# A second phase laid out anew: MLP by 256 tokens, a split down product, and one 64-wide sinkhorn chain

## The chip, the cores and the metric

The kernel runs on one core of a Trainium2 chip. The metric is the device time of one launch in microseconds, the median of several runs; lower is better. The engines are TensorE (PE), VectorE (DVE), ScalarE (ACT), GpSimd (POOL) and SyncE (SP, which issues DMAs).

## The reference, cut to what matters

2,048 tokens of 512 features pass two layers. The first is a Mamba block with an MLP behind it; the second mixes four streams of 128 features by a 4x4 matrix per token, which 50 rounds of a sinkhorn normalisation make.

```python
def _L0_attn_ref(...):
    h = res + mamba2(rmsnorm(hidden_states, ln1_w), ...)
    h2 = rmsnorm(h, ln2_w)
    mlp = silu(h2 @ gate_w.T) * (h2 @ up_w.T) @ down_w.T     # 512 -> 1792 -> 512
    return h + mlp

def _L0_ffn_ref(x, ...):                                     # per token: 4 streams of 128
    logits = rms_norm(x) @ W.T                               # 16 + 4 + 4 per token
    H_res = sinkhorn_log(H_res_logits)                       # 50 x (rows, then columns)
    H_pre, H_post = softmax(H_pre_logits), softmax(H_post_logits)
    H_res = (1 - g) * I + g * H_res
    y = einsum('btnc,btn->btc', x_streams, H_pre) @ W_branch
    x_mixed = einsum('btij,btjc->btic', H_res, x_streams)
    return x_mixed + einsum('btc,btn->btnc', y, H_post)

x = x + layernorm(_L0_attn_ref(layernorm(x), ...))
x = x + layernorm(_L0_ffn_ref(layernorm(x), ...))
```

## The kernel before

A first phase runs the Mamba block over eight tiles of 256 tokens and leaves h and the normalised, transposed h2 in HBM. The second phase, which the change rewrites, runs the MLP over four tiles of 512 tokens, in 14 steps j of 128 hidden features each. A step has 12 matmuls for gate and 12 for up (both operands split into a high and a low fp32r part, three products per 128 input features) and four plain fp32 matmuls for down. The stream mixing ("mhc") of tile m-1 is placed in the steps of tile m: norms in j = 0 and 1, logits in j = 2, x_pre in j = 4, the sinkhorn from j = 2 to 11, mixing from j = 11. The sinkhorn is two chains of 32 columns whose operations alternate. The mixing of the last tile has no MLP beside it and runs behind the last one.

Of the kernel before, what the change touches and what calls it, by code (L numbers as in the profile page):

```python
# [15 lines left out]

# [9 lines left out]
P = 128  # L26
# [10 lines left out]
TB = 512  # L37
CB = TB // P
NB = TOK // TB
# [51 lines left out]
def mamba_mlp_mhc(nc, x, w_in, w_dt, conv_w, conv_b, w_out, gate_w, up_w, down_w, ln_w,  # L91
# [6 lines left out]
    x_b = x.rearrange("(m t p) d -> m p t d", t=CB, p=P)  # L98
    out_b = out.rearrange("(m t p) d -> m p t d", t=CB, p=P)
    h_scr_b = h_scr.rearrange("(m u) p t d -> m u p t d", u=2)  # L100
    h2t_scr_b = h2t_scr.rearrange("(m u) p k q -> m u p k q", u=2)

    with ExitStack() as whole:
# [17 lines left out]
        halfc = sb(whole, "halfc", [P, CB])  # L121
        idle = sb(whole, "idle", [P, 1])
        epsc = sb(whole, "epsc", [P, CB])
        epsm = sb(whole, "epsm", [P, CB])
# [3 lines left out]
        h2_in = sem("h2t_loaded")  # L128
# [3 lines left out]
        with ExitStack() as st:  # L132


            with nc.sbuf_tensor("h2_raw", [P, KD, TB], F32) as h2_raw:
                pass
# [126 lines left out]
            with nc.Block() as block:  # L263

                @block.sync
                def _(sp):
# [35 lines left out]
                    for uu in range(2):  # L302
                        sp.dma_start(h2_raw[:, :, uu * TA:uu * TA + TA],
                                     h2t_scr_b[0, uu]).then_inc(h2_in, 16)
# [793 lines left out]
        with ExitStack() as st:  # L1098
            sb(st, "h2_raw_place", [P, KD, TB])
# [3 lines left out]
            h2_hi = sb(st, "h2_hi", [P, KD, TB], F32R)  # L1103
            h2_lo = sb(st, "h2_lo", [P, KD, TB], F32R)
            hm = sb(st, "hm", [P, CB, D])
            x1 = sb(st, "x1", [P, CB, D])
            xn = sb(st, "xn", [P, CB, D])
            th = sb(st, "th", [P, TB])
            glu = sb(st, "glu", [P, 2, TB])
            tr = sb(st, "tr", [P, D])  # L1110
            prod = tr
            mix = sb(st, "mix", [P, CB, D])
# [3 lines left out]
            eye = sb(st, "eye", [P, 4, 2, 4])  # L1116
            b6 = sb(st, "b6", [P, CB, 6])
            bm = sb(st, "bm", [P, CB, 2])
            bv = sb(st, "bv", [P, CB])
            br = sb(st, "br", [P, CB])  # L1120
            bq = sb(st, "bq", [P, CB])
            bx = sb(st, "bx", [P, CB])
            f6 = sb(st, "f6", [P, CB, 6])
            fm = sb(st, "fm", [P, CB, 2])
            fv = sb(st, "fv", [P, CB])
            fr = sb(st, "fr", [P, CB])
            fs = sb(st, "fs", [P, CB])
            lg = sb(st, "lg", [P, CB, NLOG])
            sm = sb(st, "sm", [P, CB, 8])
            smx = sb(st, "smx", [P, CB, 2])  # L1130

            zl = sb(st, "zl", [P, 2, 4, 2, 4])
            ze = sb(st, "ze", [P, 2, 4, 2, 4])
            pm = sb(st, "pm", [P, 2, 4, 2, 4])
            rowv = sb(st, "rowv", [P, 2, 4, 2])
            colv = sb(st, "colv", [P, 2, 2, 4])

            b_gate, b_up = banks[0], banks[1]
            b_down = banks[2:6]
            b_tr, b_lg = banks[6], banks[7]  # L1140

            k_in = sem("b_constants_loaded")
            UP_LOADS = [(0, 1), (1, 2), (2, 4), (4, 8), (8, NJ)]
            DOWN_LOADS = [(0, 2), (2, NJ)]
            ur_in = [sem(f"up_load{i}_done") for i in range(len(UP_LOADS))]
            dn_in = [sem(f"down_load{i}_done") for i in range(len(DOWN_LOADS))]
            up_h = sem("up_hi_ready")
            up_l = sem("up_lo_ready")
            b_su = sem("b_setup_steps")
            hm_in = sem("h_loaded")  # L1150
            xb_in = [sem(f"x_part{t}_loaded") for t in range(CB)]
# [5 lines left out]
            glu_ready = sem("glu_ready")  # L1157
            down_done = sem("down_product_done")
            mo_ready = sem("mlp_output_ready")
            c_step = sem("mhc_vector_steps")  # L1160
# [3 lines left out]
            x1_ready = sem("x1_ready")  # L1164
            mom_x = sem("x1_moments_ready")
# [4 lines left out]
            lg_done = sem("logits_done")  # L1170
            sm_in = sem("softmax_inputs_ready")
            sm_exp = sem("softmax_exps_ready")
            z_in = sem("sinkhorn_inputs_ready")
            z_exp = sem("sinkhorn_exps_ready")
            xp_ready = sem("x_pre_ready")
            xpt_done = sem("x_pre_transposed")
            xpt_ready = sem("x_pre_transpose_copied")
            br_done = sem("branch_product_done")
            mom_f = sem("mix_moments_ready")
            lnf = sem("mix_scale_ready")  # L1180
            fin_n = sem("mix_normalized")
            fin = sem("tile_output_ready")
            hres_ready = sem("stream_mixers_ready")
            ym_ready = sem("branch_share_ready")
            pool_mix = sem("gpsimd_mixing_steps")
            prod_ready = sem("mixing_products_ready")
            b_out = sem("outputs_stored")

            with nc.Block() as block:

                @block.sync
                def _(sp):
                    def load_h2(m):
                        sp.wait_ge(hl_ready, m * KD)
                        for uu in range(2):
                            sp.dma_start(h2_raw[:, :, uu * TA:uu * TA + TA],
                                         at_tile(h2t_scr_b[:, uu], m)).then_inc(h2_in, 16)

                    def load_hm(m):
                        if not (isinstance(m, int) and m == 0):  # L1200
                            sp.wait_ge(x1_ready, m * CB)
                        for uu in range(2):
                            sp.dma_start(hm[:, 2 * uu:2 * uu + 2, :], at_tile(h_scr_b[:, uu], m))\
                                .then_inc(hm_in, 16)

                    def load_x(m, t):
                        sp.dma_start(x1[:, t, :], at_tile(x_b[:, :, t], m)).then_inc(xb_in[t], 16)

                    def store(m, nxt):
                        for t in range(CB):  # L1210
                            sp.wait_ge(fin, m * CB + t + 1)
                            sp.dma_start(at_tile(out_b[:, :, t], m), mix[:, t, :]).then_inc(b_out, 16)
                            if nxt:
                                load_x(m + 1, t)

                    def load_up(i):
                        j0, j1 = UP_LOADS[i]
                        sp.dma_start(up_raw[:, j0:j1, :], up_w[:, j0:j1, :]).then_inc(ur_in[i], 16)

                    def load_down(i):  # L1220
                        j0, j1 = DOWN_LOADS[i]
                        sp.dma_start(down_sb[:, j0:j1, :], down_w[:, j0:j1, :]).then_inc(dn_in[i], 16)

                    for i in range(3):
                        load_up(i)
                    load_down(0)
                    load_up(3)
                    load_down(1)
                    load_up(4)
                    sp.dma_start(wlog[:, :, :], w_logit).then_inc(k_in, 16)  # L1230
                    sp.dma_start(wbr[:, :], w_branch).then_inc(k_in, 16)
                    load_hm(0)
                    for t in range(CB):
                        load_x(0, t)
                    load_h2(1)
                    with sp.Fori(1, NB - 1) as m:
                        load_hm(m)
                        load_h2(m + 1)
                        store(m - 1, True)
                    load_hm(NB - 1)  # L1240
                    store(NB - 2, True)
                    store(NB - 1, False)
                    sp.wait_ge(b_out, 16 * TOK // P)

                @block.gpsimd
                def _(pool):
                    g = nc.gpsimd

                    def out_scale(m):
                        pool.wait_ge(mom_b, m * CB + CB)  # L1250
                        g.tensor_tensor(bv[:, :], bm[:, :, 1], epsc[:, :], ALU.add).then_inc(lnb, 1)
                        pool.wait_ge(lnb, m * 2 + 1)
                        g.tensor_tensor(br[:, :], bv[:, :], halfc[:, :], ALU.pow).then_inc(lnb, 1)

                    def x1_add(m):
                        for t in range(CB):
                            pool.wait_ge(xb_in[t], m * 16 + 16)
                            pool.wait_ge(nb_ready, m * CB + t + 1)
                            g.tensor_tensor(x1[:, t, :], x1[:, t, :], hm[:, t, :], ALU.add).then_inc(x1_ready, 1)  # L1259

                    def x1_scales(m):
                        s = Steps(pool, lnx, 6)
                        s.begin(m)
                        pool.wait_ge(mom_x, m * CB + CB)
                        s.done(g.tensor_tensor(bv[:, :], bm[:, :, 1], epsc[:, :], ALU.add))
                        s.wait()
                        s.done(g.tensor_tensor(br[:, :], bv[:, :], halfc[:, :], ALU.pow))
                        s.wait()
                        s.done(g.tensor_tensor(bq[:, :], br[:, :], br[:, :], ALU.mult))
# [7 lines left out]

                    def pool_mixing(m):

                        t = CB - 1  # L1280
                        s = Steps(pool, pool_mix, 8)
                        s.begin(m)
                        pool.wait_ge(hres_ready, m * 2 + 2)
# [655 lines left out]
```

## Time and profile before

| | |
|---|---|
| median of 3 runs | 1022.14 us (1016.92 to 1022.78) |
| profiled execution | 1019.85 us, span 1018.1 us |
| PE busy | 823.8 us (81%) |
| PE weight loads | 606.5 us (60%) |
| DVE busy | 777.6 us (76%) |
| ACT busy | 293.1 us (29%) |
| POOL busy | 198.1 us (19%) |

The span is cut into 40 equal slices of 25.45 us; each digit is the busy share of a slice in tenths. The last row is the TensorE clock that was granted, in tenths of full speed. The second phase's first matmul starts at 335.17 us, in slice 14.

```
PE   2899999999999984899999999989999899999541000
DVE  5788788798876311116699994994999994999949998
ACT  4445565555664301111221021120022110111004
POOL 3113222222212000003000353000480001440006
PEclk9999999999998899999999999999999999955555
```

### The profile page before, as it was taken

To read this page: it belongs to the slowest core of one execution; us is meant where nothing else is said; L and a number is where in the kernel's file an instruction comes from. 1 tells how busy PE (TensorE), PEld (TensorE's weight loads), DVE (VectorE), ACT (ScalarE), POOL (GpSimd) and SP (SyncE) were. 2 spreads that over 40 slices of the span, in tenths; PEclk is the share of its full clock that TensorE was granted. 3 is DMA by queue.
4 is the path that set the end of the run, shared out by engine and by line. 5 is a ranking of instruction groups with operands and counts; after the bars stand their busy time and mean duration, and the time that the engine had idled before them with its cause. 6 is when DMAs were issued, how large, how long until landed. Compare 5 with 4: busy or idle time off the path is not lost.

```text
span 1018.1 us, 13911 instructions
## 1 busy us (share of the span) xinstructions
PE 823.8 (81%) x3840; PEld 606.5 (60%) x3840; DVE 777.6 (76%) x3715; ACT 293.1 (29%) x677; POOL 198.1 (19%) x287
## 2 busy tenths in 40 slices
PE   2899999999984899999999989999899999541000
PEld 2778787787863666666676656676557666331000
DVE  5788788798876311116699994999994999949998
ACT  4445565555664301111221021120022110111004
POOL 3113222222212000003000353000480001440006
PEclk9999999999998899999999999999999999955555
DMA  8001011101102820002000022000030000110001
GB/s 345 8 22 63 22 43 62 41 21 41 42 27 77 342 97 0 1 1 83 1 1 2 1 73 92 0 1 0 0 122 2 1 1 0 35 48 0 1 1 41
DMA packets 17404, 44.82 MB, mean 44 GB/s; under 512 B 2240, under 2 KB 6464, under 8 KB 16704
## 3 DMA queue, kind: packets, MB, share of 16 engines
q1 hardware_dynamic: 17344, 44.21, 11.9%
q14 instruction: 45, 0.37, 0.1%
q8 instruction: 15, 0.25, 0.1%
HBM read 31.62 MB, written 12.58 MB: 43 GB/s over the span
## 4 chain that ended last, share of the span: by engine, by line
DVE 28%; issue 21%; PE 11%; POOL 6%; ACT 1%; POOLq 0%; DVEq 0%; ACTq 0%
PE bank L1776 6%; DVE mix L1682 4%; DVE colv L1634 4%; DVE colv L1635 4%; DVE rowv L1629 3%; DVE pm L1630 3%; DVE rowv L1628 3%; DVE pm L1636 3%; PE bank L1806 3%; PE bank L1835 2%; POOL mix L1326 1%; POOL x L1259 1%; DVE glu L1515 1%; PE bank L1823 1%; DVE mix L1661 1%
## 5 line engine op out<-in xcount | busy, mean ns | idle before, releaser
L1806 PE MATMUL bank<-down_sb,glu 128*128 128x512 f32 x448 | 200.7, 592 | 0.0
L1806 PEld LDWEIGHTS bank<-down_sb,glu 128*128 128x128 f32 x448 | 83.7, 189 | 85.3 <-issue 82.1
L1375 ACT ACTIVATE th<-bank 128x512 f32<-128x512 f32 x56 | 33.5, 597 | 338.1 <-PE bank L1776 297.1
L1515 DVE TENSOR_TENSOR glu<-th,bank 128x512 f32<-128x512 f32 x56 | 38.3, 685 | 120.1 <-PE bank L1776 98.4
L1776 PE MATMUL bank<-h_hi,gate_hi 128*128 128x512 f32 x224 | 109.2, 488 | 5.9 <-DVE h_lo L1482 5.4
L1776 PE MATMUL bank<-h_hi,up_hi 128*128 128x512 f32 x224 | 90.8, 406 | 13.0 <-DVE glu L1515 13.0
L960 PE MATMUL bank<-u_hi,win_hi 128*128 128x256 f32 x320 | 98.3, 307 | 3.5 <-ACT dt_h L464 3.5
L960 PE MATMUL bank<-u_lo,win_hi 128*128 128x256 f32 x320 | 90.6, 283 | 0.0
L960 PE MATMUL bank<-u_hi,win_lo 128*128 128x256 f32 x320 | 90.6, 283 | 0.0
L1776 PE MATMUL bank<-h_hi,gate_lo 128*128 128x512 f32 x224 | 89.3, 399 | 0.0
L1776 PE MATMUL bank<-h_lo,gate_hi 128*128 128x512 f32 x224 | 89.1, 398 | 0.0
L1776 PE MATMUL bank<-h_hi,up_lo 128*128 128x512 f32 x224 | 88.7, 396 | 0.0
L1776 PE MATMUL bank<-h_lo,up_hi 128*128 128x512 f32 x224 | 88.4, 395 | 0.0
L1682 DVE SCALAR_TENSOR_TENSOR mix<-xn,pm,mix 128x128 f32<-128x128 f32 x176 | 79.8, 528 | 0.1
L1290 POOL TENSOR_TENSOR tr<-xn,pm 128x512 f32<-128x512 f32 x12 | 12.6, 1051 | 288.2 <-DVE pm L1644 287.5
L677 DVE SCALAR_TENSOR_TENSOR xbc<-xraw,convw_sb,xbc 128x256 f32<-128x256 f32 x144 | 66.1, 482 | 1.8 <-ACT xbc L450 1.7
L960 PEld LDWEIGHTS bank<-u_hi,win_hi 128*128 128x128 f32 x320 | 61.2, 191 | 8.9 <-ACT dt_h L464 4.5
L1634 DVE TENSOR_REDUCE colv<-pm 128x8 f32<-128x32 f32 x400 | 65.2, 204 | 0.0
L960 PEld LDWEIGHTS bank<-u_hi,win_lo 128*128 128x128 f32 x320 | 61.4, 192 | 4.1 <-issue 3.9
L1635 DVE RECIPROCAL colv<-colv 128x8 f32<-128x8 f32 x400 | 63.8, 201 | 0.0
L1629 DVE RECIPROCAL rowv<-rowv 128x8 f32<-128x8 f32 x392 | 61.9, 199 | 0.0
L1636 DVE SCALAR_TENSOR_TENSOR pm<-colv,pm 128x32 f32<-128x32 f32 x400 | 61.6, 191 | 0.0
(212 smaller groups left out, 1689.7 us busy)
## 6 DMA issues: line engine op xcount, KB each, us to landing
x_t<-in_x SPq DMA_DIRECT2D x8, 512.0 KB, 4.6
h_scr<-h SPq DMA_DIRECT2D x8, 512.0 KB, 2.6
h2t_scr<-h2t SPq DMA_DIRECT2D x8, 512.0 KB, 2.7
h_raw<-h2t_scr SPq DMA_DIRECT2D x8, 512.0 KB, 6.0
hm<-h_scr SPq DMA_DIRECT2D x8, 512.0 KB, 4.2
x<-in_x SPq DMA_DIRECT2D x16, 256.0 KB, 3.1
out<-mix SPq DMA_DIRECT2D x16, 256.0 KB, 2.0
gate_raw<-in_gate_w SPq DMA_DIRECT2D x1, 3584.0 KB, 18.6
```

Of the source, the lines that this page charges most:

```text
L677: s.done(v.scalar_tensor_tensor(xbc[:, q, ch, :], xraw[:, ch, tap:tap + TA], convw_sb[:, ch, tap:tap + 1], xbc[:, q, ch, :], ALU.mult, ALU ...
L960: ins = t_.matmul(bank[:, c * TA:c * TA + TA], wv[:, k, col:col + P], uv[:, k, :], start=(n == 0), stop=(n == 3 * KD - 1))
L1375: a.activation(th[:, :], b_gate[:, :], ACT.Silu).then_inc(th_ready, 1)
L1515: v.tensor_tensor(glu[:, j % 2, :], th[:, :], b_up[:, :], ALU.mult)\
L1628: both(lambda c: v.tensor_reduce(rowv[:, c, :, :], pm[:, c, :, :, :], AX.X, ALU.add))
L1629: both(lambda c: v.reciprocal(rowv[:, c, :, :], rowv[:, c, :, :]))
L1634: both(lambda c: v.tensor_reduce(colv[:, c, :, :], by_col(pm, c), AX.X, ALU.add))
L1635: both(lambda c: v.reciprocal(colv[:, c, :, :], colv[:, c, :, :]))
L1636: both(lambda c: v.scalar_tensor_tensor(flat_i(pm, c), col_b(c), 1.0 if last else SCALE_UP, flat_i(pm, c), ALU.mult, ALU.mult))
L1682: step(v.scalar_tensor_tensor(dst, xn[:, t, jj * P:jj * P + P], pm[:, t // 2, ii, t % 2, jj:jj + 1], dst, ALU.mult, ALU.add), wait=False)
L1776: ins = t_.matmul(bank[:, :], wv[:, j, k * P:k * P + P], hv[:, k, :], start=(n == 0), stop=(n == 3 * KD - 1))
L1806: ins = t_.matmul(b_down[t][:, :], glu[:, j % 2, t * P:t * P + P], down_sb[:, j, :], start=(j == 0), stop=(j == NJ - 1))
```

## The change

The MLP's tile is 256 tokens, so 8 tiles x 14 steps make 112 steps w in one unrolled list. A step's products have two buffers each, and TensorE issues the gate and up of step w+1 behind the down of step w-1. Down's weights and the GLU are split into high and low fp32r parts like gate and up; the low parts of down's weights are made once, written to HBM and read again by every tile through a ring of three slots. The stream mixing works on units of four blocks of 128 tokens. Unit c starts at step 28(c+1); its sinkhorn is one chain of 64 columns, of which VectorE takes 12 operations in every step, alternating with the other ("wide") operations of the step. GpSimd keeps only the small scale operations; ScalarE makes the products of two of the four mixing blocks, VectorE adds them. x1 and the normalised streams share one buffer (`xs`), from which the final addition gets x1 back by the scale `xri`. After step 111, 48 steps without MLP follow.

```diff
-TB = 512
-CB = TB // P
-NB = TOK // TB
+NI = NA * NJ
+UNIT = 4
+NU = TOK // P // UNIT
+QUOTA = 12
+RING = 3
+XS = 8
...
-            down_sb = sb(st, "down_sb", [P, NJ, D])
-            glu = sb(st, "glu", [P, 2, TB])
+            dn_hi = sb(st, "dn_hi", [P, NJ, D], F32R)
+            dn_lo, dn_raw = over_raw(st, "dn", [P, RING, D])
+            g_hi = sb(st, "g_hi", [P, 2, TA], F32R)
+            g_lo = sb(st, "g_lo", [P, 2, TA], F32R)
...
-            pm = sb(st, "pm", [P, 2, 4, 2, 4])
+            pm = sb(st, "pm", [P, 2, 4, UNIT, 4])
...
+            AFTER = 48
+            MIX_AT = 33
+            FINAL_AT = (37, 38, 41, 42)
+            NORM_AT = (36, 37, 40, 41)
+            def unit_start(c):
+                return NJ * 2 * (c + 1)
+            def tile_start(m):
+                return NJ * (m + 1)
...
+                    def next_down(i):
+                        s = i % RING
+                        if i < NJ:
+                            sp.wait_ge(dl_ready, i + 1)
+                            sp.dma_start(lo_scr[i], dn_lo[:, s, :].bitcast(F32)).then_inc(dl_out[s], 16)
+                        if i + RING < NI:
+                            sp.wait_ge(down_done, i + 1)
+                            if i < NJ:
+                                sp.wait_ge(dl_out[s], 16 * (i // RING + 1))
+                            load_down(i + RING)
...
-                    def x1_add(m):
-                        for t in range(CB):
-                            pool.wait_ge(xb_in[t], m * 16 + 16)
-                            pool.wait_ge(nb_ready, m * CB + t + 1)
-                            g.tensor_tensor(x1[:, t, :], x1[:, t, :], hm[:, t, :], ALU.add).then_inc(x1_ready, 1)
...
+                    def glu_high(i):
+                        q = i % 2
+                        act.wait_ge(glu_ready, i + 1)
+                        if i > 1:
+                            act.wait_ge(down_done, i - 1)
+                        a.copy(g_hi[:, q, :], th[:, q, :]).then_inc(gh_ready, 1)
...
+                    def products(b, n0, n1):
+                        c, k = divmod(b, UNIT)
+                        if n0 == 0:
+                            act.wait_ge(hres_ready, c + 1)
+                        for n in range(n0, n1):
+                            done = (b // 2) * 8 + n
+                            if done >= 2:
+                                act.wait_ge(mix_added, done - 1)
+                            jj, half = n // 2, n % 2
+                            for ii in (2 * half, 2 * half + 1):
+                                ins = a.activation(prod[:, ii * P:ii * P + P], xs[:, b % XS, jj * P:jj * P + P],
+                                                   ACT.Copy, scale=pm[:, c % 2, ii, k, jj:jj + 1])
+                            ins.then_inc(prod_ready, 1)
...
+                    def gate_up(i):
+                        q = i % 2
+                        dve.wait_ge(th_ready, i + 1)
+                        dve.wait_ge(up_done, i + 1)
+                        v.tensor_tensor(th[:, q, :], th[:, q, :], b_up[q][:, 0:TA], ALU.mult)\
+                            .then_inc(glu_ready, 1)
+                    def glu_low(i):
+                        q = i % 2
+                        dve.wait_ge(gh_ready, i + 1)
+                        if i > 1:
+                            dve.wait_ge(down_done, i - 1)
+                        v.tensor_tensor(g_lo[:, q, :], th[:, q, :], g_hi[:, q, :].bitcast(F32), ALU.subtract)\
+                            .then_inc(gl_ready, 1)
...
-                        both(lambda c: v.tensor_reduce(colv[:, c, :, :], by_col(pm, c), AX.X, ALU.add))
-                        both(lambda c: v.reciprocal(colv[:, c, :, :], colv[:, c, :, :]))
-                        both(lambda c: v.scalar_tensor_tensor(flat_i(pm, c), col_b(c), 1.0 if last else SCALE_UP,
-                                                              flat_i(pm, c), ALU.mult, ALU.mult))
...
+                            s.wait()
+                            s.done(v.tensor_reduce(colv[:, :, :], by_col(p4), AX.X, ALU.add))
+                            yield
+                            s.wait()
+                            s.done(v.reciprocal(colv[:, :, :], colv[:, :, :]))
+                            yield
+                            s.wait()
+                            s.done(v.scalar_tensor_tensor(flat_i(p4), col_b, 1.0 if n == SINK - 1 else SCALE_UP,
+                                                          flat_i(p4), ALU.mult, ALU.mult))
+                            yield
...
+                    def add_products(b):
+                        c, k = divmod(b, UNIT)
+                        dve.wait_ge(ini_ready, b // 2 + 1)
+                        for n in range(8):
+                            done = (b // 2) * 8 + n
+                            cols = slice(n % 2 * 2 * P, n % 2 * 2 * P + 2 * P)
+                            dve.wait_ge(prod_ready, done + 1)
+                            if n > 1:
+                                dve.wait_ge(mix_added, done - 1)
+                            v.tensor_tensor(mix[:, k, cols], mix[:, k, cols], prod[:, cols], ALU.add)\
+                                .then_inc(mix_added, 1)
+                            yield
+                        dve.wait_ge(mix_added, (b // 2) * 8 + 8)
+                        yield from mix_stats(b)
...
+                    def final(b):
+                        dve.wait_ge(fin_n, b + 1)
+                        v.scalar_tensor_tensor(mix[:, b % UNIT, :], xs[:, b % XS, :], xri[:, b:b + 1],
+                                               mix[:, b % UNIT, :], ALU.mult, ALU.add).then_inc(fin, 1)
+                        yield
...
+                    def wide(w):
+                        for m in range(NA):
+                            if w == tile_start(m):
+                                yield from mlp_out(m)
+                            if w == tile_start(m) + 2:
+                                yield from x1_sum(m)
+                            if w == tile_start(m) + 4:
+                                yield from streams(m)
+                        for c in range(NU):
+                            s, b = w - unit_start(c), c * UNIT
+                            if s == 8:
+                                yield from logits(c)
+                            if s in (10, 11):
+                                yield from x_pre(b + (s - 10) * 2)
+                                yield from x_pre(b + (s - 10) * 2 + 1)
+                            for k in (0, 2):
+                                at = MIX_AT + k * 2
+                                if s == at:
+                                    part[0] = mixing(b + k)
+                                    yield from islice(part[0], 12)
+                                if s == at + 1:
+                                    yield from part[0]
+                                if s == at + 2:
+                                    part[0] = add_products(b + k + 1)
+                                    yield from islice(part[0], 4)
+                                if s == at + 3:
+                                    yield from part[0]
+                            for k in range(UNIT):
+                                if s == FINAL_AT[k]:
+                                    yield from final(b + k)
...
+                    for w in range(NI + AFTER):
+                        for c in range(NU):
+                            if w == unit_start(c) + 9:
+                                chain = sinkhorn(c)
+                            if w == unit_start(c) + MIX_AT:
+                                for _ in chain:
+                                    pass
+                        quota = QUOTA
+                        if w < NI:
+                            gate_up(w)
+                            for _ in range(2):
+                                next(chain, None)
+                                quota -= 1
+                            glu_low(w)
...
+                        for _ in wide(w):
+                            if quota > 0:
+                                next(chain, None)
+                                quota -= 1
+                        for _ in range(quota):
+                            next(chain, None)
...
-                        for t in range(CB):
-                            ins = t_.matmul(b_down[t][:, :], glu[:, j % 2, t * P:t * P + P], down_sb[:, j, :],
-                                            start=(j == 0), stop=(j == NJ - 1))
...
+                        for t in range(CA):
+                            n = 0
+                            for gv, wv in ((g_hi, dn_hi[:, j, :]), (g_hi, dn_lo[:, i % RING, :]), (g_lo, dn_hi[:, j, :])):
+                                ins = t_.matmul(b_down[t][:, :], gv[:, q, t * P:t * P + P], wv,
+                                                start=(j == 0 and n == 0), stop=(j == NJ - 1 and n == 2))
+                                n += 1
...
+                    for w in range(NI + AFTER):
+                        if 0 < w <= NI:
+                            down(w - 1)
...
+                        if w + 1 < NI:
+                            gate(w + 1)
...
+                        if w + 1 < NI:
+                            up(w + 1)
```

## Rows read from the trace of the kernel before

**Rows 1.** Timeline, TensorE: start and length in us, operation, count; three matmul forms.
```profile
182.20 0.29 PE L960 MATMUL bank<-u_lo,win_hi 128*128 128x256 f32 x1
182.32 0.28 PE L960 MATMUL bank<-u_hi,win_hi 128*128 128x256 f32 x1
...
604.02 0.39 PE L1776 MATMUL bank<-h_hi,up_lo 128*128 128x512 f32 x1
604.25 0.39 PE L1776 MATMUL bank<-h_lo,up_hi 128*128 128x512 f32 x1
...
879.59 4.46 PE L1806 MATMUL bank<-down_sb,glu 128*128 128x512 f32 x10
```

**Rows 2.** Busy time by stretch, in one tile's steps: busy and instructions per engine, clock.
```profile
617.00:753.00 136.00, 128.91 (x489) 88.32 (x487) 121.33 (x740) 23.64 (x50) 26.60 (x37) 0.97 0.09 28
```

**Rows 3.** Timeline, VectorE, behind the MLP's end: two dependent operations before the last sinkhorn.
```profile
916.03 0.18 DVE L1615 TENSOR_REDUCE smx<-sm 128x8 f32<-128x32 f32 x1
916.25 0.20 DVE L1616 RECIPROCAL smx<-smx 128x8 f32<-128x8 f32 x1
```

More of the change, by code:

```diff
@@ L15 @@
 from contextlib import ExitStack
+from itertools import islice
 import concourse.bass as bass
@@ L1115, in mamba_mlp_mhc @@
             sg = sb(st, "sg", [P, 4])
[L1116 to L1127, printed above, removed]
@@ new lines, in mamba_mlp_mhc @@
+            NBLK = TOK // P
+            b6 = sb(st, "b6", [P, CA, 6])
+            bm = sb(st, "bm", [P, NBLK, 2])
+            bv = sb(st, "bv", [P, NBLK])
+            br = sb(st, "br", [P, NBLK])
+            x6 = sb(st, "x6", [P, CA, 6])
+            xm = sb(st, "xm", [P, NBLK, 2])
+            xv = sb(st, "xv", [P, NBLK])
+            xr = sb(st, "xr", [P, NBLK])
+            xq = sb(st, "xq", [P, NBLK])
+            xbx = sb(st, "xbx", [P, NBLK])
+            xri = sb(st, "xri", [P, NBLK])
@@ L1220, in load_down @@
                     def load_down(i):
[L1221 to L1225, printed above, removed]
+                        s = i % RING
+                        if i < NJ:
+                            sp.dma_start(dn_raw[:, s, :], down_w[:, i, :]).then_inc(dr_in[s], 16)
+                        else:
+                            sp.dma_start(dn_lo[:, s, :].bitcast(F32), lo_scr[i % NJ]).then_inc(dr_in[s], 16)
@@ L1245, in _ @@
+                    for t in range(UNIT):
+                        sp.wait_ge(b_out[t], 16 * NU)
                 @block.gpsimd
@@ L1465, in _ @@
-                    body(0, True, False, 0)
-                    with act.Fori(1, NB - 1) as m:
-                        body(m, True, True, m - 1)
-                    body(NB - 1, True, True, NB - 2)
-                    body(0, False, True, NB - 1)
+                    down_high(0)
+                    gate_silu(0)
+                    for w in range(NI + AFTER):
+                        if w < NI:
+                            glu_high(w)
+                        for m in range(NA):
+                            if w == tile_start(m) + 5:
+                                tr_copy(m * CA)
+                            if w == tile_start(m) + 6:
+                                tr_copy(m * CA + 1)
+                        for c in range(NU):
+                            s, b = w - unit_start(c), c * UNIT
+                            if 11 <= s < 11 + UNIT:
+                                xpre_copy(b + s - 11)
+                            for k in (1, 3):
+                                at = MIX_AT + (k - 1) * 2
+                                if s == at:
+                                    branch_share(b + k)
+                                if s == at + 2:
+                                    products(b + k, 2, 4)
+                                if s == at + 3:
+                                    products(b + k, 6, 8)
+                        if w + 1 < NI:
+                            gate_silu(w + 1)
+                        if w < NJ:
+                            if w + 2 < NJ:
+                                up_high(w + 2)
+                            if w + 1 < NJ:
+                                down_high(w + 1)
+                            if w == 5:
+                                h2_high(1)
+                        elif w < NI - NJ and w % NJ == 7:
+                            h2_high(w // NJ + 1)
+                        for c in range(NU):
+                            s, b = w - unit_start(c), c * UNIT
+                            if s == 8:
+                                softmax_exp(c)
+                                sink_exp(c)
+                            if 11 <= s < 11 + UNIT:
+                                branch_copy(b + s - 11)
+                            for k in (1, 3):
+                                at = MIX_AT + (k - 1) * 2
+                                if s == at + 1:
+                                    products(b + k, 0, 2)
+                                if s == at + 2:
+                                    products(b + k, 4, 6)
+                            for k in range(UNIT):
+                                if s == NORM_AT[k]:
+                                    mix_norm(b + k)
@@ new lines, in streams, with by_row @@
+                    def streams(m):
+                        dve.wait_ge(lnx, m * 7 + 2)
+                        for t in range(CA):
+                            b = m * CA + t
+                            v.tensor_scalar(xs[:, b % XS, :], xs[:, b % XS, :], xm[:, b, 0:1], xr[:, b:b + 1],
+                                            ALU.subtract, ALU.mult).then_inc(xn_ready, 1)
+                            yield
+                    def by_row(z):
+                        return z.rearrange("p i t j -> p (i t) j")
@@ new lines, in x_pre @@
+                    def x_pre(b):
+                        c, k = divmod(b, UNIT)
+                        s = Steps(dve, xp_step, 3)
+                        s.begin(b)
+                        dve.wait_ge(sm_ready, c + 1)
+                        if b >= UNIT and k % 2 == 0:
+                            dve.wait_ge(mx_step, ((b - UNIT) // 2 + 1) * 20)
+                        if b >= UNIT and k % 2 == 1:
+                            dve.wait_ge(ini_ready, (b - UNIT) // 2 + 1)
+                        dst = ybr[:, b % UNIT, :]
+                        for n4 in range(4):
+                            src, wgt = xs[:, b % XS, n4 * P:n4 * P + P], sm[:, c % 2, k, n4:n4 + 1]
+                            if n4 == 0:
+                                s.done(v.tensor_scalar(dst, src, wgt, None, ALU.mult))
+                            else:
+                                s.wait()
+                                ins = v.scalar_tensor_tensor(dst, src, wgt, dst, ALU.mult, ALU.add)
+                                if n4 < 3:
+                                    s.done(ins)
+                                else:
+                                    ins.then_inc(xp_ready, 1)
+                            yield
+                        s.end()
@@ new lines, in mix_stats, with mixing @@
+                    def mix_stats(b):
+                        if b > 0:
+                            dve.wait_ge(mom_f, b)
+                        v.bn_stats(f6[:, :], mix[:, b % UNIT, :]).then_inc(f_stats, 1)
+                        yield
+                        dve.wait_ge(f_stats, b + 1)
+                        v.memset(idle[:, :], 0.0)
+                        v.bn_aggr(fm[:, b, :], f6[:, :]).then_inc(mom_f, 1)
+                        yield
+                    def mixing(b):
+                        c, k = divmod(b, UNIT)
+                        s = Steps(dve, mx_step, 20)
+                        s.begin(b // 2)
+                        dve.wait_ge(hres_ready, c + 1)
+                        dve.wait_ge(yb_ready, b + 1)
+                        if b >= UNIT:
+                            dve.wait_ge(b_out[k], 16 * c)
+                        for ii in range(4):
+                            s.done(v.tensor_scalar(mix[:, k, ii * P:ii * P + P], ybr[:, b % UNIT, :],
+                                                   sm[:, c % 2, k, 4 + ii:5 + ii], None, ALU.mult))
+                            yield
+                        for jj in range(4):
+                            for ii in range(4):
+                                dst = mix[:, k, ii * P:ii * P + P]
+                                s.wait(3)
+                                s.done(v.scalar_tensor_tensor(dst, xs[:, b % XS, jj * P:jj * P + P],
+                                                              pm[:, c % 2, ii, k, jj:jj + 1], dst,
+                                                              ALU.mult, ALU.add))
+                                yield
+                        s.wait()
+                        s.end()
+                        yield from mix_stats(b)
@@ L1758, in _ @@
-                    body(0, True, False, 0)
-                    with dve.Fori(1, NB - 1) as m:
-                        body(m, True, True, m - 1)
-                    body(NB - 1, True, True, NB - 2)
-                    body(0, False, True, NB - 1)
+                    down_low(0)
+                    chain = iter(())
+                    for w in range(NI + AFTER):
+                        for c in range(NU):
+                            if w == unit_start(c) + 9:
[4 more added lines that the diff above has]
+                        quota = QUOTA
+                        if w < NI:
+                            gate_up(w)
[3 more added lines that the diff above has]
+                            glu_low(w)
+                        if w < NJ:
+                            if w + 2 < NJ:
+                                up_low(w + 2)
+                            if w + 1 < NJ:
+                                down_low(w + 1)
+                            if w == 3:
+                                setup()
+                            if w == 6:
+                                h2_low(1)
+                        elif w < NI - NJ and w % NJ == 8:
+                            h2_low(w // NJ + 1)
+                        for _ in wide(w):
[4 more added lines that the diff above has]
+                            next(chain, None)
@@ L1810, in stream_transpose, with gate @@
-                    def stream_transpose(c, t):
-                        i = c * CB + t
-                        last = isinstance(c, int) and c == NB - 1
-                        pe.wait_ge(xn_ready, i + 1)
-                        if last and t == 1:
-                            pe.wait_ge(glu_ready, NB * NJ)
-                        elif last and t >= 2:
-                            pe.wait_ge(xt_ready, i - 1)
-                        elif not (isinstance(c, int) and i == 0):
-                            pe.wait_ge(xt_ready, i)
-                        bank = b_up if last and t % 2 else b_tr
+                    def gate(i):
+                        if i % NJ == 0:
+                            pe.wait_ge(hl_ready, (i // NJ) * 2 + 2)
+                        if i > 1:
+                            pe.wait_ge(th_ready, i - 1)
+                        product(i, b_gate, gate_hi, gate_lo, gate_done)
@@ new lines, in up, with down @@
+                    def up(i):
+                        if i < NJ:
+                            pe.wait_ge(up_l, i + 1)
+                        if i > 1:
+                            pe.wait_ge(glu_ready, i - 1)
+                        product(i, b_up, up_hi, up_lo, up_done)
+                    def down(i):
+                        m, j = divmod(i, NJ)
+                        q = i % 2
+                        pe.wait_ge(gl_ready, i + 1)
+                        if j == 0 and m > 0:
+                            pe.wait_ge(mo_ready, m * CA)
+                        if m == 0:
+                            pe.wait_ge(dl_ready, i + 1)
+                        else:
+                            pe.wait_ge(dr_in[i % RING], 16 * (i // RING + 1))
+                        for t in range(CA):
+                            n = 0
+                            for gv, wv in ((g_hi, dn_hi[:, j, :]), (g_hi, dn_lo[:, i % RING, :]), (g_lo, dn_hi[:, j, :])):
+                                ins = t_.matmul(b_down[t][:, :], gv[:, q, t * P:t * P + P], wv,
+                                                start=(j == 0 and n == 0), stop=(j == NJ - 1 and n == 2))
+                                n += 1
+                        ins.then_inc(down_done, 1)
@@ new lines, in branch @@
+                    def branch(b):
+                        pe.wait_ge(xpt_ready, b + 1)
+                        t_.matmul(b_lg[:, BR0:BR0 + P], xpt[:, :], wbr[:, :], start=True, stop=True)\
+                            .then_inc(br_done, 1)
+                    gate(0)
+                    up(0)
+                    for w in range(NI + AFTER):
+                        if 0 < w <= NI:
+                            down(w - 1)
+                        for m in range(NA):
+                            if w == tile_start(m) + 5:
+                                stream_transpose(m * CA)
+                            if w == tile_start(m) + 6:
+                                stream_logits(m * CA)
+                                stream_transpose(m * CA + 1)
+                            if w == tile_start(m) + 7:
+                                stream_logits(m * CA + 1)
+                        for c in range(NU):
+                            s, b = w - unit_start(c), c * UNIT
+                            if 11 <= s < 11 + UNIT:
+                                branch_transpose(b + s - 11)
+                        if w + 1 < NI:
+                            gate(w + 1)
+                        for c in range(NU):
+                            s, b = w - unit_start(c), c * UNIT
+                            if 11 <= s < 11 + UNIT:
+                                branch(b + s - 11)
+                        if w + 1 < NI:
+                            up(w + 1)
```

899 lines of the change are left out of this document (356 added, 543 removed).

## The prediction

> Until 884 us TensorE bounds the second phase; behind that only VectorE's last sinkhorn runs. VectorE is close behind: busy 121.33 of 136 us in one tile's stretch [rows 2].
>
> On TensorE, gate and up go from 1,344 matmuls 0.23 us apart to 2,688 at 0.12, about 305 to 322 us; down goes from 448 records of 0.44 to 672 at 0.23, about 197 to 153 [rows 1]. That removes about 27 us. What little else is there, transposes and logits, stays.
>
> VectorE gains work in each 28 steps that replace a tile of 14: the low half of every GLU (28 x about 0.38 us, estimate), the x1 and final additions taken from GpSimd (about 5.5), and sixteen half-width product additions (about 6); it loses a third mixing block and GpSimd's contention (about 9). A link of one dependent chain costs 0.22 us at 32 wide [rows 3], so about 0.25 at 64; twelve fill 3.0 us of a 4.2 us step, and the two GLU operations nearly fill the rest. Weaving hides some links, but the fixed quota makes steps with mixing, x-pre or norms run 2 to 5 us over. I put these stalls at 33 us, so the MLP ends about 6 us later than now.
>
> The tail is 134 us now, 32 of it before the softmax sums [rows 1, 3]. After the change a quarter of unit two's chain and its mixing also lie behind the MLP, in order ahead of or woven into the last chain: about 12 us more, net of hiding. In all 6 + 12 = 18 us: 1040 us.
>
> It would come out faster if woven links cost nearly nothing and the bursts fit into the double buffers: TensorE's 27 us would then show, less 10 us of tail, near 1005 us.
>
> Predicted 1040 us, range 1000 to 1072; faster 0.28, within 1% 0.16, slower 0.56.

## The result, and the profile after

The changed kernel takes 1050.6 us (median of 4 runs, 1049.34 to 1053.1) against 1022.1: slower by 2.9%, ratio 1.0287 with a 95% interval of 1.0265 to 1.0309. The profiled executions have spans of 1051.3 and 1018.1 us: they lie 33.2 us apart and the medians 28.5, since the profiled one of the changed kernel was the slowest of its four.

The page after: busy time per engine, and the slices of PE, DVE and of the granted clock.

```profile
PE 807.7 (77%) x5408; PEld 723.1 (69%) x5408; DVE 808.5 (77%) x2749; ACT 374.8 (36%) x939; POOL 125.7 (12%) x267
...
PE   2899989999974899999999988799986997201000
DVE  5788788879774455223798887998979988998887
...
PEclk9999999999996999999999989999988999555555
```

The rows of PE and DVE among the slices before hold three digits too many; on the page of the kernel before they read:

```profile
PE   2899999999984899999999989999899999541000
DVE  5788788798876311116699994999994999949998
```

PE fell by 16 us (823.8 before), DVE rose by 31 (777.6). PE, at 8 or 9 in every slice of the MLP before, falls to 7 and to 6 in two of them, and the part behind the MLP, where DVE has nearly all the work, is longer. The two parts are best read apart. First the MLP: the stretch, then the busy time of PE, its weight loads, DVE, ACT and POOL, from the MLP's first matmul to its last, of the kernel before and then of the changed one; the third number from the end is the granted clock.

```profile
335.00:884.10 549.10, 530.47 (x1972) 361.44 (x1972) 400.12 (x2272) 89.56 (x183) 87.79 (x109) 0.98 0.11 38
```

```profile
336.00:887.40 551.40, 518.94 (x3564) 483.62 (x3564) 403.00 (x1459) 160.85 (x408) 33.30 (x95) 0.97 0.29 92
```

PE's busy time fell by 11.5 us and its idle time rose from 18.6 (549.10 - 530.47) to 32.5. So the MLP gained nothing: it is 2.3 us longer, and ends 3.3 us later. DVE's busy time in it hardly changed (400 and 403 us); what matters is how it lies in the steps. What PE waited for in it, the changed kernel (us in all, times, longest):

```profile
PE bank L1897 <- DVE g_lo L1545: 18.9, 13, 3.6
PE bank L1926 <- DVE ybr L1721: 8.9, 2, 4.5
PE bank L1930 <- ACT xpt L1405: 4.4, 3, 1.7
```

Down waits for the GLU's low half, and the branch's transpose for VectorE's x_pre sums (`ybr`). Both come late in few steps. One of them on VectorE's timeline: `th` is the GLU product that opens a step, so the step from 652.20 lasted to 660.89, 8.7 us.

```profile
652.20 0.41 DVE L1537 TENSOR_TENSOR th<-th,bank 128x256 f32<-128x256 f32 x1
...
653.08 0.42 DVE L1545 TENSOR_TENSOR g_lo<-th,g_hi 128x256 fp32r<-128x256 f32 x1
653.42 0.34 DVE L1755 SCALAR_TENSOR_TENSOR mix<-xs,pm,mix 128x128 f32<-128x128 f32 x1
653.69 0.22 DVE L1696 SCALAR_TENSOR_TENSOR pm<-colv,pm 128x64 f32<-128x64 f32 x1
...
658.49 1.13 DVE L1721 SCALAR_TENSOR_TENSOR ybr<-xs,sm,ybr 128x128 f32<-128x128 f32 x3
...
660.89 0.41 DVE L1537 TENSOR_TENSOR th<-th,bank 128x256 f32<-128x256 f32 x1
```

TensorE's timeline at the same place: it stood still for 4.49 us.

```profile
659.67 0.47 PE L1926 MATMUL bank<-ident,ybr 128*128 128x128 f32 x1 [4.49 <-DVE ybr L1721]
```

Meanwhile VectorE was busy nearly throughout: in the five stretches of 5 us from 645 to 670 us for 23.95 of 25 us, TensorE for 15.65. One of the five, with the columns of the MLP's rows above:

```profile
655.00:660.00 5.00, 0.52 (x3) 0.33 (x3) 4.86 (x21) 0.00 (x0) 1.52 (x4) 0.92 0.35 105
```

The longest wait for `g_lo`, 3.65 us, has a cause of its own. The quota of 12 operations a step does not quite fit the chain in: when the mixing of a unit is due, VectorE first works off what is left of its chain, from 617.40 us to the next step's GLU product 15 links and the closing operation (`eye`) with nothing woven in, 4.3 us.

```profile
617.40 0.27 DVE L1690 TENSOR_REDUCE colv<-pm 128x16 f32<-128x64 f32 x1
...
621.54 0.28 DVE L1701 SCALAR_TENSOR_TENSOR pm<-pm,sg,eye 128x64 f32<-128x64 f32 x1
621.74 0.41 DVE L1537 TENSOR_TENSOR th<-th,bank 128x256 f32<-128x256 f32 x1
```

Now the tail: the last matmul of down, then VectorE's end of the third unit's chain (`eye`), the logits and the softmax sums of the last unit, the end of its chain, and the last addition.

```profile
886.95 0.39 PE L1897 MATMUL bank<-dn_hi,g_lo 128*128 128x512 f32 x1
```

```profile
913.69 0.28 DVE L1701 SCALAR_TENSOR_TENSOR pm<-pm,sg,eye 128x64 f32<-128x64 f32 x1
...
926.07 0.19 DVE L1630 TENSOR_REDUCE smx<-lg 128x8 f32<-128x32 f32 x1
...
927.54 0.18 DVE L1659 TENSOR_REDUCE smx<-sm 128x8 f32<-128x32 f32 x1
...
1020.80 0.28 DVE L1701 SCALAR_TENSOR_TENSOR pm<-pm,sg,eye 128x64 f32<-128x64 f32 x1
...
1047.99 0.75 DVE L1780 SCALAR_TENSOR_TENSOR mix<-xs,xri,mix 128x512 f32<-128x512 f32 x1 [2.09 <-ACT mix L1437]
```

The tail is 1051.3 - 887.3 = 164.0 us, against 1018.1 - 884.05 = 134.1 before [rows 1]: 29.9 us more, with the MLP's 3.3 later end the whole distance of the two spans. The end of the last chain in the kernel before:

```profile
990.26 0.41 DVE L1644 SCALAR_TENSOR_TENSOR pm<-pm,sg,eye 128x32 f32<-128x32 f32 x2
```

So the softmax sums, 32 us behind the MLP's end before [rows 3], now come 40 us behind it; from them to the end of the chain it took 74 us and now takes 93; and the mixing behind the chain took 28 us and now takes 30.5. The 93 us hold the third unit's remaining mixing too, woven into the chain; behind 954 us no other operation of VectorE stands in the chain. One round of it there, six links (a link is one operation of the chain) with nothing beside them:

```profile
1018.33 0.26 DVE L1690 TENSOR_REDUCE colv<-pm 128x16 f32<-128x64 f32 x1
1018.62 0.25 DVE L1693 RECIPROCAL colv<-colv 128x16 f32<-128x16 f32 x1
1018.91 0.22 DVE L1696 SCALAR_TENSOR_TENSOR pm<-colv,pm 128x64 f32<-128x64 f32 x1
...
1019.96 0.26 DVE L1690 TENSOR_REDUCE colv<-pm 128x16 f32<-128x64 f32 x1
```

It takes 1.63 us (1018.33 to 1019.96), 0.27 a link.

### The profile page after: what moved, and what is told of

Read it like the earlier page. It is cut to its first block, busy times and chain, and to the rows that moved or that the text cites. A ratio compares the mean times of both kernels' runs of the same rounds, so it can differ in the third digit from the quotient of the medians.

```text
span 1051.3 us, 16648 instructions
## 1 busy us (share of the span) xinstructions
PE 807.7 (77%) x5408; PEld 723.1 (69%) x5408; DVE 808.5 (77%) x2749; ACT 374.8 (36%) x939; POOL 125.7 (12%) x267
## 4 chain that ended last, share of the span: by engine, by line
PE 34%; DVE 26%; ACT 4%; issue 3%; DMA 1%; POOL 0%; POOLq 0%; DVEq 0%; ACTq 0%; SPq 0%
PE bank L1865 21%; PE bank L1897 11%; DVE rowv L1683 3%; DVE rowv L1680 2%; DVE pm L1696 2%; DVE colv L1693 2%; DVE mix L1755 2%; DVE colv L1690 2%; DVE pm L1686 2%; ACT prod L1431 2%; ACT g_hi L1384 1%; PE bank L1918 1%; DVE th L1537 1%; DVE g_lo L1545 1%; DVE mix L1780 1%
## 5 line engine op out<-in xcount | busy, mean ns | idle before, releaser
L1865 PE MATMUL bank<-h_hi,gate_hi 128*128 128x256 f32 x448 | 132.2, 295 | 6.0 <-DVE h_lo L1512 6.0
L1865 PE MATMUL bank<-h_hi,gate_lo 128*128 128x256 f32 x448 | 129.4, 289 | 0.0
L1865 PE MATMUL bank<-h_lo,gate_hi 128*128 128x256 f32 x448 | 129.2, 288 | 0.0
L1865 PE MATMUL bank<-h_hi,up_hi 128*128 128x256 f32 x448 | 129.1, 288 | 0.0
L1865 PE MATMUL bank<-h_hi,up_lo 128*128 128x256 f32 x448 | 128.1, 286 | 0.0
L1865 PE MATMUL bank<-h_lo,up_hi 128*128 128x256 f32 x448 | 127.9, 286 | 0.0
L1897 PE MATMUL bank<-dn_hi,g_hi 128*128 128x512 f32 x224 | 91.1, 407 | 19.0 <-DVE g_lo L1545 18.9
L1865 PEld LDWEIGHTS bank<-h_hi,gate_hi 128*128 128x128 f32 x448 | 88.4, 197 | 10.6 <-DVE h_lo L1512 6.4
L1897 PE MATMUL bank<-dn_lo,g_hi 128*128 128x512 f32 x224 | 89.5, 400 | 0.0
L1897 PE MATMUL bank<-dn_hi,g_lo 128*128 128x512 f32 x224 | 88.6, 395 | 0.0
```

The lines of the kernel that those rows point to most:

```text
L1865: ins = t_.matmul(bank[q][:, 0:TA], wv[:, j, k * P:k * P + P], hv[:, m % 2, k, :], start=(n == 0), stop=(n == 3 * KD - 1))
L1897: ins = t_.matmul(b_down[t][:, :], gv[:, q, t * P:t * P + P], wv, start=(j == 0 and n == 0), stop=(j == NJ - 1 and n == 2))
```

## The experiments

All five start from the changed kernel; "MLP end" and "tail" are read from each profile as above. The kernel before ran again beside each experiment, and the ratios go by those executions, so they are not the quotients of the medians shown.

| kernel | median us | ratio to before (95%) | MLP end | tail |
|---|---|---|---|---|
| before | 1022.1 | 1 | 884.0 | 134.1 |
| changed | 1050.6 | 1.0287 (1.0265 to 1.0309) | 887.3 | 164.0 |
| two chains | 1040.7 | 1.0202 (1.0165 to 1.0239) | 885.0 | 153.4 |
| no low half of the GLU | 1036.0 | 1.0138 (1.0093 to 1.0183) | 870.3 | 163.9 |
| third unit done in time | 1033.0 | 1.0135 (1.0097 to 1.0172) | 883.8 | 147.0 |
| down in plain fp32 | 1056.0 | 1.0353 (1.0317 to 1.0389) | 891.0 | 163.2 |
| two chains, third unit in time | 1025.1 | 1.0034 (1.0018 to 1.0050) | 884.2 | 138.0 |

### Two chains of 32 columns again

```diff
-            pm = sb(st, "pm", [P, 2, 4, UNIT, 4])
+            pm = sb(st, "pm", [P, 2, 2, 4, 2, 4])     # unit parity, half, i, t, j
...
+                    def both(s, op):
+                        for h in range(2):
+                            s.wait(1)
+                            s.done(op(h))
...
-                            s.wait()
-                            s.done(v.reciprocal(colv[:, :, :], colv[:, :, :]))
+                            both(s, lambda h: v.reciprocal(colv[:, h, :, :], colv[:, h, :, :]))
                             yield
```

> The changed kernel with one part undone: each unit's sinkhorn runs again as two chains of 32 columns whose operations alternate, one pair per place in the list, so the weave with the wide operations and the quota of 12 places are kept. Theory A (the 64-wide chain is what lengthens the tail, since each of its links waits for the one before: 0.273 us a link in the changed kernel's tail, against 0.232 us a pair before): some 290 links of the tail have no wide operation beside them and lose 0.04 us each, the tail shortens by 11 us, the MLP lengthens by 3 to 5 us since a pair hides less behind a wide operation, the whole is about 1044 us. Rival (VectorE is short of issue room, so merging the chains was a gain): 12 more operations a step make the MLP 10 us longer or more and the tail no shorter, about 1060 us.

Measured: 1040.7 us; the tail is 10.6 us shorter, the MLP 2.3 us shorter too. Its timeline shows one round of pairs in the stretch behind the MLP:

```profile
890.01 0.30 DVE L1695 TENSOR_REDUCE rowv<-pm 128x8 f32<-128x32 f32 x2
890.23 0.32 DVE L1697 RECIPROCAL rowv<-rowv 128x8 f32<-128x8 f32 x2
...
891.17 0.30 DVE L1706 SCALAR_TENSOR_TENSOR pm<-colv,pm 128x32 f32<-128x32 f32 x2
891.40 0.30 DVE L1695 TENSOR_REDUCE rowv<-pm 128x8 f32<-128x32 f32 x2
```

1.39 us a round (890.01 to 891.40) for the same 64 columns, in twelve instructions in place of six. Theory A holds for the tail. Its 3 to 5 us for the MLP did not show: the MLP ends 2.3 us sooner, which is less than the changed kernel's own executions differ by (3.8 us), so merging the chains shows no gain there either.

### VectorE without the low half of the GLU

ScalarE's silu, which waited for the low half, waits for the high half too.

```diff
-                            glu_low(w)
...
-                        pe.wait_ge(gl_ready, i + 1)
+                        pe.wait_ge(gh_ready, i + 1)
...
-                            for gv, wv in (..., (g_lo, dn_hi[:, j, :])):
+                            for gv, wv in (..., (g_hi, dn_hi[:, j, :])):
```

> The changed kernel without VectorE's subtraction that makes the GLU's low half; the third product of down reads the high half a second time, so TensorE's work is the same and the low part of the GLU is left out of the result. It takes 112 operations of 0.43 us, 48 us, from VectorE. Theory A (TensorE waits in the MLP because VectorE's steps are too full, and this new work is part of it): the MLP ends 12 to 20 us earlier than its 887 us, the tail stays at 164 us, the whole is about 1035 us. Rival (the stalls hang on single late results, the x_pre sums and the copies of ScalarE, or on the streamed weights, not on VectorE's load): the MLP ends less than 5 us earlier, the whole is 1046 us or more.

Measured: 1036.0 us; the MLP ends 17.0 us earlier, the tail is unchanged. TensorE's waits in the MLP:

```profile
PE bank L1896 <- ACT g_hi L1384: 8.9, 6, 2.5
PE bank L1925 <- DVE ybr L1721: 8.8, 2, 4.4
PE bank L1929 <- ACT xpt L1405: 2.8, 3, 1.0
```

Down's waits fell from 18.9 to 8.9 us, those for x_pre stayed. In all TensorE was idle 12.0 us less (20.5 of 534.3 us), and its busy time fell by 5.2 us for the same matmuls, with 28 us of the lower granted clock in the MLP in place of 36. Theory A; the rival has its share in the 8.8 us of x_pre. The edit takes an operation off VectorE and also a link off the path from the GLU to down, and does not tell the two apart; that VectorE was busy 23.95 of 25 us around the longest stall speaks for its load.

### The third unit's chain done within the MLP

```diff
+                        rounds = 37 if c == NU - 2 else SINK
-                        for n in range(SINK):
+                        for n in range(rounds):
...
```

> The changed kernel with 37 in place of 50 sinkhorn rounds for the third unit alone, so that its chain is done within the MLP; 13 rounds of that unit are left out. It takes 78 links, 20 us, out of the stretch right behind the MLP. Theory A (the last unit's chain starts late because VectorE first has to finish the unit before, in order): the tail shortens by 14 to 18 us, the MLP is unchanged, the whole is about 1035 us. Rival (the last chain waits for its own norms, transposes and logits, which took 33 us behind the MLP in the kernel before too): the tail shortens by less than 6 us, the whole is 1045 us or more.

Measured: 1033.0 us, the tail 17.0 us shorter. The milestones of VectorE's tail:

```profile
883.90 0.28 DVE L1702 SCALAR_TENSOR_TENSOR pm<-pm,sg,eye 128x64 f32<-128x64 f32 x1
...
905.68 0.19 DVE L1630 TENSOR_REDUCE smx<-lg 128x8 f32<-128x32 f32 x1
...
1000.36 0.28 DVE L1702 SCALAR_TENSOR_TENSOR pm<-pm,sg,eye 128x64 f32<-128x64 f32 x1
```

The logits of the last unit come 22 us behind the MLP's end (883.8) in place of 39, and the last chain is as long as it was. Theory A; its norms, transposes and logits were ready 17 us sooner once the leftover of the third unit was gone.

### Down in plain fp32

```diff
-                        for t in range(CA):
-                            for gv, wv in ((g_hi, dn_hi[:, j, :]), (g_hi, dn_lo[:, i % RING, :]), (g_lo, dn_hi[:, j, :])):
-                                ins = t_.matmul(b_down[t][:, :], gv[:, q, t * P:t * P + P], wv, ...)
+                        for t in range(CA):
+                            ins = t_.matmul(b_down[t][:, :], th[:, q, t * P:t * P + P], dn_sb[:, j, :],
+                                            start=(j == 0), stop=(j == NJ - 1))
```

`glu_high`, `glu_low`, `down_high`, `down_low`, the ring and its stream go too.

> The changed kernel with another part undone: down again in plain fp32, two matmuls of 0.86 us a step in place of six of 0.23, the weights loaded once, no GLU halves, no ring and no stream. TensorE gains 40 us of work, VectorE loses 48 us of GLU subtractions and 8 of weight subtractions, ScalarE 45 us of copies. Theory A (the split pays on TensorE, but half or more of the gain is lost in stalls behind VectorE): the MLP ends 15 to 25 us later than its 887 us, with stalls under 12 us in place of 33, the whole is about 1070 us. Rival (the split with its stream and its GLU halves is what costs): the whole is 1045 us or less.

Measured: 1056.0 us, between the two theories: the MLP ends 3.7 us later, not 15 to 25. The MLP's row, and then TensorE's waits:

```profile
336.00:891.00 555.00, 544.14 (x3340) 433.27 (x3340) 349.77 (x1336) 110.25 (x282) 33.43 (x95) 0.99 0.11 39
```

```profile
PE bank L1873 <- DVE ybr L1675: 7.2, 2, 3.6
PE bank L1877 <- ACT xpt L1377: 3.1, 3, 1.4
PE bank L1845 <- DVE th L1499: 0.4, 2, 0.2
```

TensorE is busy 25.2 us longer than in the changed kernel, not 40, and idle 10.9 us in place of 32.5. The mean granted clock is 0.99 in place of 0.97, worth about 11 of the missing 15 us (an estimate: 0.02 of 551). So the split saves TensorE 25 us of busy time and the kernel 5.4.

### Both edits of the tail together

The two-chain kernel with `rounds = 37 if c == NU - 2 else SINK`.

> The changed kernel with both edits of the tail together: the sinkhorn as two alternating chains of 32 columns, and 37 in place of 50 rounds for the third unit (13 rounds of it are left out). Theory A (the tail's 30 us over the kernel before are the longer links and the unit before in VectorE's order, and nothing else of size): the two gains add, the tail falls from 164 to about 137 us against 134 in the kernel before, the whole is 1020 to 1026 us, the time of the kernel before. Rival (a further cost sits in the tail, the mixing by ScalarE's products and VectorE's additions first of all, or the gains overlap): the tail stays over 143 us, the whole is 1030 us or more.

Measured: 1025.1 us, tail 138.0 us. The gains nearly add (10.6 + 17.0 = 27.6 against 26.0 measured). Theory A; some 4 us of the tail remain over the kernel before (138.0 against 134.1), and 2.6 of them lie behind the last chain (30.4 us against 27.8).

## Why the prediction came out as it did

The forecast was slower, 1040 us, with a tail 12 us longer and an MLP that ends 6 us later. It came out 1050.6. The mechanism was right: stalls eat what TensorE gains, and the tail grows. The term that was mis-sized is the tail, 29.9 us longer and not 12.

**Main cause.** The kernel lost 28.5 us (1050.6 against 1022.1) because its tail, where VectorE works nearly alone behind the MLP, grew from 134.1 to 164.0 us, as the profiled executions show it. Two things make up most of that. With the sinkhorn split again into two alternating chains of 32 columns the tail fell to 153.4 us and the kernel to 1040.7. With the third unit's chain cut from 50 to 37 rounds, so that it ends within the MLP, the tail fell to 147.0 and the kernel to 1033.0. With both it was 138.0 and the kernel 1025.1 us, 0.3% over the kernel before (0.2 to 0.5). The second edit leaves work out, so it shows what the leftover costs where it stands, not what a better place would cost.

**The tail (forecast +12, measured +29.9).** The forecast's 12 us stood for a quarter of the third unit's chain and for its mixing, net of hiding. It had no term for the last chain's own links. It put a link of the 64-wide chain at 0.25 us, from 0.22 for a dependent link 32 wide, but the kernel before alternated two such chains, so that a pair for all 64 columns took 0.23. The 64-wide link takes 0.27 (six links in 1.63 us), a pair 0.23 (six pairs in 1.39 us). In a pair one operation runs while the other chain's next one has to wait; the merged operation has nothing beside it except where a wide operation is woven in, and behind 954 us, for 242 links, the last chain has none. That is 0.24 us a round, and 10.6 us of tail.

The leftover was too small in the forecast as well. The 13 rounds alone, 78 links of 0.27 us or 21 us by themselves, cost 17.0 us of tail: VectorE takes its list in order, so links of the third unit stand ahead of the norms and the logits that the last chain waits for. Only 19 other operations stand among the 78 links (887.4 to 913.7 us), so little was hidden.

The Trainium skill, "VectorE: DVE Perf Modes", section "The DRAIN you can't avoid", says that a Vector operation does not start until the one before has left the pipe, that in its measurement of tensor_copy a semaphore between them costs nothing extra, and that an operation which isn't held starts earlier. This case's trace bears out the last part: operations of two independent 32-wide chains start 0.11 to 0.12 us apart (a pair in 0.23), dependent ones of that width 0.22 (916.03 and 916.25 us in the kernel before); so with operations this small, waiting for the one before did cost time.

**TensorE's saving (forecast -27, measured -11.5 of busy time).** Down's six split matmuls do take 0.23 us each in place of plain fp32's two of 0.86. The forecast had transposes and logits stay as they were, but those of two more blocks now fall inside the MLP, about 1.2 us a block (four transposes in 0.36 us, 615.99 to 616.35, and eight logit matmuls in 0.81, 563.13 to 563.94). TensorE also ran longer at the lower granted clock of the two, 36 us of the MLP against 19, which is at most 9 us (an estimate: half of the difference). Some 4 of the 15.5 us remain unexplained.

**The stalls (forecast 33 us, so that the MLP ends 6 us later; it ended 3.3 later).** TensorE idled 32.5 us in the MLP, but 18.6 of that was there before, so the increase is 14, against a smaller saving; the two errors cancel, and that the MLP's end came out near the forecast was luck. The cause was as forecast, VectorE's full steps. Leaving out the GLU's low half, 112 operations of 0.43 us on VectorE with TensorE's work unchanged, ended the MLP 17.0 us earlier, 12.0 of it idle time of TensorE. The steps where mixing and x_pre are woven with the chain took up to 8.7 us, where TensorE needs 4.3 (24 matmuls of 0.12 and 6 of 0.23), and stalled it for up to 4.5 us at a time; the other long wait, 3.65 us, came right behind the 15 links that the quota had left over (by the timeline; no run takes them away). Putting down back into plain fp32 gave TensorE 25 us more busy time and took 22 us of its idle time away, so the split is worth 5.4 us (1056.0 against 1050.6), not the 25 that TensorE saves.

**The other side (faster, near 1005 us, if woven links cost nearly nothing and bursts fit into the double buffers).** The bursts did not fit: the longest overran the buffers, as the 4.5 us waits show.

## What to carry to other kernels

Before merging two independent chains into a wider one, compare a dependent link with an alternating pair: here the narrow pair was faster (0.23 against 0.27 us), and filling the gaps with other work only helps where there is other work. When a faster engine hands time back, check that the engine beside it has room for the helper operations in its fullest steps; of TensorE's 25 us from the split of down 5 were left. In a list that one engine takes in order, look at what stands behind the last overlapped step: of an earlier unit's leftover there, 21 us of links, 17 counted.

## What the runs showed of the hardware that was not expected

A wide addition on GpSimd costs VectorE about 1 us. Sixteen 128x128 operations of VectorE's mixing took 4.28 us in the kernel before while GpSimd had only 128x1 operations, 5.30 beside one 512-wide addition on GpSimd and 9.34 beside five: 1.0 us for each addition of 1.4. The same sixteen take 4.28 in the changed kernel, with GpSimd idle. VectorE and GpSimd before:

```profile
874.03 4.28 DVE L1682 SCALAR_TENSOR_TENSOR mix<-xn,pm,mix 128x128 f32<-128x128 f32 x16
...
879.79 5.30 DVE L1682 SCALAR_TENSOR_TENSOR mix<-xn,pm,mix 128x128 f32<-128x128 f32 x16
...
990.71 9.34 DVE L1682 SCALAR_TENSOR_TENSOR mix<-xn,pm,mix 128x128 f32<-128x128 f32 x16
```

```profile
880.66 1.38 POOL L1326 TENSOR_TENSOR mix<-mix,x 128x512 f32<-128x512 f32 x1
...
992.13 1.37 POOL L1305 TENSOR_TENSOR mix<-mix,tr 128x512 f32<-128x512 f32 x1 [87.35 <-ACT tr L1428]
```

VectorE after:

```profile
1021.91 4.28 DVE L1755 SCALAR_TENSOR_TENSOR mix<-xs,pm,mix 128x128 f32<-128x128 f32 x16
```

The forecast had allowed 9 us a unit for fewer mixing blocks and less contention together. The Trainium skill, "GPSIMD Engine Reference", section "8. Key points", says that GpSimd shares its SBUF interfaces with VectorE, with contention where a Vector instruction has two SBUF inputs; the trace agrees, 0.58 us an operation beside the five additions against 0.27 without.

A stall of TensorE can cost more than itself. After 3.65 us of waiting its matmuls of 512 columns came 0.43 us apart in place of 0.23, and the granted clock of that stretch (620 to 630 us) was 0.58, so most of it was spent at 1.2 GHz, the lower of the two levels.

```profile
623.11 0.79 PE L1897 MATMUL bank<-dn_hi,g_hi 128*128 128x512 f32 x1 [3.65 <-DVE g_lo L1545]
623.70 0.63 PE L1897 MATMUL bank<-dn_lo,g_hi 128*128 128x512 f32 x1
624.12 0.63 PE L1897 MATMUL bank<-dn_hi,g_lo 128*128 128x512 f32 x1
```
